# A third layer that mixes rows with its attention ahead of the weight matrix

### Which function is being tuned?

```python
def _L2_gnn_ref(hidden_state, adjacent_matrix, W, a):
    Wh = jnp.einsum('bsi,io->bso', hidden_state, W)
    Wh1 = Wh @ a[:OUT_F, :]
    Wh2 = Wh @ a[OUT_F:, :]
    e = Wh1 + jnp.swapaxes(Wh2, 1, 2)
    e = jax.nn.leaky_relu(e, negative_slope=ALPHA)
    attention = jnp.where(adjacent_matrix > 0.5, e, NEG_INF)
    attention = jax.nn.softmax(attention, axis=1)
    h_prime = jnp.einsum('bst,bto->bso', attention, Wh)
    return jax.nn.elu(h_prime)

h = jnp.maximum(_layernorm(x, axis=-1), 0.0)
x = x + _L0_gnn_ref(h, adj, ...)   # query-key weights, exp, normalised, times values
h = jnp.maximum(_layernorm(x, axis=-1), 0.0)
x = x + _L1_gnn_ref(h, adj, ...)   # two hops through a transition matrix
h = jnp.maximum(_layernorm(x, axis=-1), 0.0)
x = x + _L2_gnn_ref(h, adj, L2_gnn_W, L2_gnn_a)
h = jnp.maximum(_layernorm(x, axis=-1), 0.0)
x = x + _L3_gnn_ref(h, adj, ...)   # one softmax weight per row, times values
```

### Which lines change?

The third layer uses that attention times (rows times W) is (attention times rows) times W. The clipped rows now stand as they are, with rows on the partitions. `gmix2` multiplies them with the attention and thereby turns them too, ScalarE copies the upper part and VectorE makes the lower part of the result, and `wh` comes last and is read for the elu. The factor 1/std goes into the attention. The two scores of each row are no longer columns of the weight product: VectorE multiplies the clipped rows with two rows of scores, which four transposes spread over the partitions once (`score_turn`), and sums. ScalarE clips the rows (`relu2`) where GpSimd centred them. `colrstd3` goes from VectorE to GpSimd. All banks of PSUM and the orders of all engines are new, in all four layers; the two first stores are issued in the other order.

```diff
-            def do_norm2p(p, j):
-                last = pool.tensor_scalar(normed[:, p, j, 0:D], x[:, p, j], float(D), negtotal2[:, p, j:j + 1], ALU.mult, ALU.add)
+            def do_vareps2(p):
+                last = pool.tensor_scalar(vareps2[:, p], squares2[:, p], 1.0 / D, LN_EPS, ALU.mult, ALU.add)
...
             def do_att2(p, j):
-                last = pool.tensor_scalar(att2[:, p, j], att2[:, p, j], suminv2[:, p, j:j + 1], 1.0, ALU.mult, ALU.mult)
+                last = pool.tensor_scalar(att2[:, p, j], att2[:, p, j], suminv2[:, p, j:j + 1], rstd2[:, p, j:j + 1], ALU.mult, ALU.mult)
...
+            def do_relu2(p, j):
+                last = act.activation(normed[:, p, j, 0:D], x[:, p, j], ACT.Relu, bias=negtotal2[:, p, j:j + 1])
...
-            def do_hi2(p):
-                last = act.activation(h_hi[:, p], turn2(p), ACT.Relu)
+            def do_hi2(p, j):
+                last = act.activation(h_hi[:, p, :, N * j:N * (j + 1)], gmix2(p)[:, :, N * j:N * (j + 1)], ACT.Copy)
...
-            def do_wh_cols(p, j):
-                last = act.activation(cols2[:, p, :, j], wh(p)[:, j, D:D + 2], ACT.Identity, scale=rstd2[:, p, j:j + 1])
-            def do_wh_out(p, j):
-                last = act.activation(wh_sb[:, p, j], wh(p)[:, j, 0:D], ACT.Identity, scale=rstd2[:, p, j:j + 1])
...
-            def do_turn2(p, j):
+            def do_gmix2(p, j):
                 for c in range(C):
-                    last = pe.transpose(turn2(p)[:, c, N * j:N * (j + 1)], normed[:, p, j, P * c:P * (c + 1)], ident[:, :])
+                    last = pe.matmul(gmix2(p)[:, c, N * j:N * (j + 1)], normed[:, p, j, P * c:P * (c + 1)], att2[:, p, j], start=True, stop=True)
...
+            def do_score_turn(v):
+                for c in range(C):
+                    last = pe.transpose(score_turn[:, D * v + P * c:D * v + P * (c + 1)], attention_cols[:, 1, c, v:v + 1].broadcast_to([P, P]), ident[:, :])
...
             def do_wh_hi(p, j):
-                last = accumulate(pe, wh(p)[:, j, 0:D + 2], [(h_hi[:, p, :, N * j:N * (j + 1)], w) for w in w_wh], start=True)
+                last = accumulate(pe, wh(p)[:, j], [(h_hi[:, p, :, N * j:N * (j + 1)], w) for w in w_wh], start=True)
...
-            def do_mix2(p, j):
-                last = pe.matmul(mix2(p)[:, j], att2[:, p, j], wh_sb[:, p, j], start=True, stop=True)
...
+            def do_score_col(p, v, j):
+                last = vec.scalar_tensor_tensor(col_terms[v][:, p, j], normed[:, p, j, 0:D], 1.0, score_rows[:, v], ALU.mult, ALU.mult,
+                                                accum_out=cols2_sums[:, p, v, j:j + 1])
+            def do_score_scaled(p):
+                last = vec.tensor_tensor(cols2[:, p], cols2_sums[:, p], rstd2[:, p:p + 1].broadcast_to([P, 2, G]), ALU.mult)
...
             def do_elu_pos(p, j):
-                last = vec.scalar_tensor_tensor(x[:, p, j], mix2(p)[:, j], 0.0, x[:, p, j], ALU.max, ALU.add)
+                last = vec.scalar_tensor_tensor(x[:, p, j], wh(p)[:, j], 0.0, x[:, p, j], ALU.max, ALU.add)
```

More of the change, by code:

```diff
@@ L29 @@
 S_WK, S_WQ, S_BQ, S_A1, S_BK, S_BV1, S_A2, S_VB, S_TERMS, S_COLS = 0, 256, 512, 513, 515, 516, 518, 520, 521, 525
[L32 to L53, removed]
+WARM_BANK = 3
+KQW_BANK = 0
+SMALL0_BANK = 2
+VBIAS_BANK = 4
+SCORE_TURN_BANK = 4
+TURN0_BANK = (6, 3, 3, 3)
+TURN1_BANK = (2, 5, 2, 5)
+GMIX2_BANK = (2, 2, 7, 7)
+TURN3_BANK = (2, 4, 7, None)
+KEYQ_BANK = (7, 0, 7, 4)
+SCORE0_BANK = (6, 0, 7, 0)
+SJROW_BANK = (1, 2, 5, 6)
+TRANST_BANK = (5, 4, 1, 7)
+WH1ROW_BANK = (5, 7, 6, 6)
+W3ROW_BANK = (5, 5, 3, None)
+ADJK_BANK = (3, 4, 4, None)
+VAL0_BANK = (4, 6, 0, 5)
+MIX0_BANK = (1, 1, 1, 4)
+HOP2_BANK = (2, 3, 2, 6)
+HOP10_BANK = (6, 0, 3, 0)
+WH_BANK = (4, 3, 4, 5)
+VQK_BANK = (0, 2, 0, 6)
 QK_BANK = (None, None, None, 6)
-TURN3F_BANK = (None, None, None, 4)
+TURN3F_BANK = (None, None, None, 5)
 ADJKF_BANK = (None, None, None, 6)
-W3ROWF_BANK = (None, None, None, 6)
-SUM3_BANK = (4, 6, 7, None)
-SUM3F_BANK = (None, None, None, 2)
+W3ROWF_BANK = (None, None, None, 4)
+SUM3_BANK = (5, 4, 2, None)
+SUM3F_BANK = (None, None, None, 4)
 def accumulate(pe, out, terms, start=False, stop=False, seeded=False):
@@ L166, in graph_layers_kernel @@
         turn1 = by_half(TURN1_BANK)
-        turn2 = by_half(TURN2_BANK)
+        gmix2 = by_half(GMIX2_BANK)
         turn3 = by_half(TURN3_BANK)
@@ L269, in graph_layers_kernel @@
         s_hop0_t = sem("hop0_t")
-        s_turn2 = sem("turn2")
+        s_gmix2 = sem("gmix2")
         s_wh_lo = sem("wh_lo")
         s_wh1row = sem("wh1row")
-        s_mix2 = sem("mix2")
+        s_score_turn = sem("score_turn")
+        s_score_col = sem("score_col")
+        s_score_scaled = sem("score_scaled")
+        s_vareps2 = sem("vareps2")
         s_turn3 = sem("turn3")
@@ L587, in _ @@
             pool.wait_ge(s_rstd1, 2)
+            do_norm1(1, 1)
             do_norm1(1, 0)
-            do_norm1(1, 1)
+            pool.wait_ge(s_att0_up, 4)
+            do_att0_rest(2)
+            pool.wait_ge(s_aggr1, 6)
+            do_mom1(3)
+            pool.wait_ge(s_mom1, 3)
+            do_rstd1(3)
             pool.wait_ge(s_rowinv1, 1)
@@ L609, in _ @@
             do_trans(1, 0)
[L610 to L616, removed]
+            do_lower_wh()
+            pool.wait_ge(s_square2, 2)
+            do_vareps2(0)
+            pool.wait_ge(s_vareps2, 1)
+            do_rstd2(0)
             pool.wait_ge(s_rowinv1, 3)
@@ L774, in do_elu_exp @@
             def do_elu_exp(p, j):
-                last = act.activation(elu_exp[:, p, j, 0:D], mix2(p)[:, j], ACT.Exp)
+                last = act.activation(elu_exp[:, p, j, 0:D], wh(p)[:, j], ACT.Exp)
                 last.then_inc(s_elu_exp, 1)
@@ L988, in _ @@
+            do_relu2(1, 1)
+            act.wait_ge(s_masked2, 1)
+            do_exp2(0, 0)
+            act.wait_ge(s_masked2, 2)
+            do_exp2(0, 1)
+            act.wait_ge(s_hop1_t, 6)
+            do_hop1_up(2)
+            do_leaky1(3, 1)
+            act.wait_ge(s_leaky1, 8)
+            do_exp1(3)
             act.wait_ge(s_wh1row, 4)
             do_leaky2(1, 0)
+            do_leaky2(1, 1)
+            act.wait_ge(s_gmix2, 2)
+            do_hi2(0, 1)
+            act.wait_ge(s_masked2, 4)
@@ L990, in _ @@
+            do_exp2(1, 0)
+            do_hi2(0, 0)
+            do_exp2(1, 1)
+            act.wait_ge(s_transT, 8)
+            do_transT_up(3)
             act.wait_ge(s_x2, 6)
             do_negtotal2(2)
-            act.wait_ge(s_transT, 8)
-            do_transT_up(3)
-            act.wait_ge(s_mix2, 1)
-            do_elu_exp(0, 0)
-            do_leaky2(1, 1)
+            act.wait_ge(s_negtotal2, 3)
+            do_relu2(2, 0)
+            do_square2(2, 0)
+            do_relu2(2, 1)
             act.wait_ge(s_elu_pos, 1)
@@ L1052, in _ @@
             do_hi3(1)
-            act.wait_ge(s_rstd2, 4)
-            do_wh_cols(3, 0)
-            act.wait_ge(s_wh_lo, 8)
-            do_wh_cols(3, 1)
-            do_qk_out(0, 1)
-            act.wait_ge(s_mix2, 5)
+            act.wait_ge(s_gmix2, 6)
+            do_hi2(2, 0)
+            do_square3(1, 0)
+            do_square3(1, 1)
+            do_hi2(2, 1)
+            act.wait_ge(s_wh1row, 8)
+            do_leaky2(3, 0)
+            do_leaky2(3, 1)
+            act.wait_ge(s_masked2, 7)
@@ L1366, in _ @@
             do_turn0(2, 1)
-            do_val0_hi(3, 1)
+            do_val0_hi(3, 0)
+            do_val0_lo(3, 0)
+            pe.wait_ge(s_x1, 1)
+            pe.wait_ge(s_att0_rest, 2)
+            do_mix0(1, 1)
+            do_val0_lo(3, 1)
             pe.wait_ge(s_keyq_out, 3)
+            do_score0(3, 1)
             do_score0(3, 0)
-            do_val0_lo(3, 0)
-            do_val0_lo(3, 1)
-            pe.wait_ge(s_x1, 1)
+            pe.wait_ge(s_x1, 2)
+            do_mix0(1, 0)
             pe.wait_ge(s_hi0, 4)
-            do_val0_hi(2, 0)
@@ L1410, in _ @@
+            do_sjrow(0, 0)
+            do_hop10_hi(0, 1)
+            pe.wait_ge(s_x1, 5)
+            pe.wait_ge(s_norm1, 3)
+            do_turn1(1, 1)
+            pe.wait_ge(s_norm1, 4)
+            do_turn1(1, 0)
+            do_hop10_lo(0, 1)
+            pe.wait_ge(s_hop2_rest, 1)
             pe.wait_ge(s_att0_rest, 4)
             do_mix0(2, 1)
+            pe.wait_ge(s_leaky1, 2)
             do_mix0(2, 0)
-            pe.wait_ge(s_hop2_cols, 1)
-            pe.wait_ge(s_x1, 6)
-            do_sjrow(0, 0)
@@ L1470, in _ @@
+            pe.wait_ge(s_hop2_cols, 3)
+            do_sjrow(2, 0)
+            do_sjrow(2, 1)
             do_hop2_hi(3, 1)
-            pe.wait_ge(s_hop2_rest, 3)
-            do_sjrow(2, 0)
+            pe.wait_ge(s_attention_columns, 8)
+            do_score_turn(1)
+            do_hop2_lo(3, 1)
             do_hop2_hi(3, 0)
-            pe.wait_ge(s_norm2p, 2)
-            do_turn2(0, 1)
-            pe.wait_ge(s_lo1, 4)
+            pe.wait_ge(s_hop1_rest, 2)
+            do_hop0_t(1, 1)
@@ L1505, in _ @@
```

(195 more changed lines are left out.)

964 lines of the change are left out of this document (402 added, 562 removed).

### What did one profiled run look like?

The page is one execution under the profiler, slowest core; times in us unless marked ns, Lnnn a source line. Parts: engine busy times, 40 slices in busy tenths (PEclk is TensorE's granted clock), DMA queues, the critical chain, the costliest instruction groups (busy, mean ns, idle before and its releaser), DMA issues.

```text
span 90.0 us, 1808 instructions; the slowest of 8 cores (88.5 to 90.0 us)
## 1 busy us (share of the span) xinstructions
PE 84.5 (94%) x586; PEld 77.6 (86%) x586; DVE 62.7 (70%) x247; ACT 60.2 (67%) x191; POOL 52.4 (58%) x100
## 2 busy tenths in 40 slices
PE   5999999789999999999999999999999999899960
PEld 4888998679999988897999899998999998799750
DVE  0137998396996988947669935749569285983890
ACT  5001773759889774276197548999999997999200
POOL 0058877644989677699830395742953915179300
PEclk9999999999999999999999999999999999999999
DMA  0999979897000000000000000000000000000354
GB/s 15 272 223 284 271 122 235 290 282 267 35 0 0 7 7 0 0 0 0 0 0 0 7 0 0 0 0 0 0 4 7 0 0 4 0 0 0 122 174 171
DMA packets 4293, 6.29 MB, mean 70 GB/s; under 512 B 438, under 2 KB 2748, under 8 KB 4284
## 3 DMA queue, kind: packets, MB, share of 16 engines
q1 hardware_dynamic: 4284, 6.19, 24.7%
HBM read 5.14 MB, written 1.05 MB: 69 GB/s over the span
## 4 chain that ended last, share of the span: by engine, by line
PE 70%; DMA 13%; DVE 8%; POOL 3%; SPq 1%; issue 1%; DVEq 1%; ACT 0%; POOLq 0%
PE psum L66 41%; DMA w_value<-value_in 9%; PE psum L1129 7%; DMA x<-x_in 4%; PE psum L1244 3%; PE psum L1189 3%; PE psum L1183 3%; PE psum L1194 2%; PE psum L1229 2%; DVE row_terms L1897 1%; PE psum L1264 1%; PE psum L1260 1%; PE psum L1214 1%; PE psum L1240 1%; PE psum L1249 1%
## 5 line engine op out<-in xcount | busy, mean ns | idle before, releaser
L66 PE MATMUL psum<-w_hi,h_hi 128*128 128x258 f32 (+4 forms) x84 | 26.3, 331 | 0.0
L66 PE MATMUL psum<-w_lo,h_hi 128*128 128x258 f32 (+4 forms) x84 | 24.8, 312 | 0.0
L66 PE MATMUL psum<-w_hi,h_lo 128*128 128x258 f32 (+4 forms) x84 | 19.3, 329 | 0.0
L66 PEld LDWEIGHTS psum<-w_hi,h_hi 128*128 128x128 f32 x84 | 15.9, 189 | 0.8 <-issue 0.3
L66 PEld LDWEIGHTS psum<-w_lo,h_hi 128*128 128x128 f32 x84 | 15.9, 189 | 0.5
L66 PEld LDWEIGHTS psum<-w_hi,h_lo 128*128 128x128 f32 x84 | 12.6, 190 | 0.3
L483 POOL TENSOR_SCALAR normed<-x,negtotal 128x256 f32<-128x256 f32 x8 | 3.9, 500 | 7.8 <-ACT negtotal L738 7.8
L1135 PE MATMUL psum<-ones_r 128*128 128x512 f32 x16 | 6.3, 549 | 1.0 <-DVE ones_r L1687 1.0
L491 POOL TENSOR_SCALAR normed<-x,negtotal 128x256 f32<-128x256 f32 x8 | 3.8, 480 | 5.4 <-ACT negtotal L746 5.4
L1135 PEld LDWEIGHTS psum<-ones_r 128*128 128x128 f32 x16 | 4.4, 280 | 2.0 <-DVE ones_r L1687 1.0
L1731 DVE BATCH_NORM_STATS2 stats<-x 128x6 f32<-128x256 f32 x8 | 3.2, 406 | 3.2 <-DMA x<-x_in 3.2
(11 more groups left out here) (185 smaller groups left out, 267.3 us busy)
## 6 DMA issues: line engine op xcount, KB each, us to landing
x<-x_in SPq DMA_DIRECT2D x4, 256.0 KB, 5.6
y_out<-y SPq DMA_DIRECT2D x8, 128.0 KB, 1.9
w_all<-weights_in SPq DMA_DIRECT2D x1, 770.0 KB, 10.4
w_all<-weights_in SPq DMA_DIRECT2D x1, 642.0 KB, 8.4
w_setup<-setup_in SPq DMA_DIRECT2D x2, 262.5 KB, 4.4
adjT<-adjT_in SPq DMA_DIRECT2D x4, 128.0 KB, 7.6
attention_rows<-attention_in SPq DMA_DIRECT2D x1, 512.0 KB, 7.2
adj<-adj_in SPq DMA_DIRECT2D x4, 128.0 KB, 7.8
```

The lines of the kernel that those rows point to most:

```text
L66: last = pe.matmul(out, a, b, start=(start and n == 0), stop=(stop and n == len(steps) - 1), skip_group_check=seeded)
```

### What were the times without the change?

| what | before |
|---|---|
| measured time | 91.57 us |
| profiled execution | 91.75 us, span 90.0 us |
| spans of the 8 cores | 88.5 to 90.0 us |
| PE busy | 84.5 us, 94%, 586 matmuls |
| DVE busy | 62.7 us, 70% |
| ACT busy | 60.2 us, 67% |
| POOL busy | 52.4 us, 58% |
| chain that ended last | PE 70%, DMA 13%, DVE 8%, POOL 3% |

### What was expected?

TensorE was taken as the bound from 46 to 80 us, busy 33.74 of 34. Its terms, -1.76 + 0.44 + 0 = -1.3 us, with 0.2 us given back, led to 90.5 us, between 89.6 and 91.6.

### Did it help?

New time over old: 1.005, so close to no change.

The changed kernel takes 92.1 us (median of 6 runs, 91.91 to 92.32), the kernel before 91.57 us (6 runs, 91.31 to 91.76). The ratio is 1.005 with a 95% interval of 1.0032 to 1.0068: it is slower by half a per cent. The prediction was 90.5 us.

A forecast was written before the change was run, and what follows sets the result against it.

The forecast's parts named there:

- TensorE's sum: Third layer on TensorE: sixteen transposes gone, -1.76 us, four new ones +0.44, attention product a draw; in all -1.3 us.
- the chain from x to the elu keeps about its length: Each pair's third layer: product, split and weights move behind the softmax at about equal length; 0.2 us of gain given back.
- A saving on TensorE: TensorE from 46 to 80 us: the -1.3 us comes nearly all from a stretch without gaps.
- ScalarE did not get lighter: ScalarE, second bound at 5.94 of 6 us from 64 to 70: forecast to lose scaling and two columns, gain the clip, get lighter.
- The strongest way to the other side: VectorE's sums delay the last pair's scores, TensorE idles before the fourth layer: 92.2 us; slower by over 0.2% got 0.21.

### Why was the prediction wrong?

- **The main cause, as far as the traces show it.** The last pair's chain through the third layer became 1.2 us longer, and TensorE, which should have turned its saving into time, waited instead. From its second layer's x to its third layer's x the last pair needed 12.01 us before and 13.21 us after (means of eight cores). It entered the layer 0.88 us sooner and left it 0.32 us later.
- **TensorE's sum was right.** Sixteen transposes of 0.11 us away, four new ones, and about as much for the product with the attention: -1.3 us was predicted. With each matmul counted by the usual distance from its start to the next one's, TensorE's work in the whole kernel went from 78.3 to 77.0 us, 1.3 us less (an estimate from the traces).
- **The step that failed: "the chain from x to the elu keeps about its length", with 0.2 us given back for it.** The chain has two parts. Its back, from the last pair's attention to its third-layer x, went from 2.83 to 4.51 us: +1.68 us. The kernel before had split the rows and multiplied them with the weights ahead of the softmax, since the scores were two columns of that product; the change puts the product's split (0.66 us on ScalarE, 0.76 us on VectorE) and the weight product behind it, and nothing else of the last pair can go on until they are done. The front, from x to the attention, lost split and weight product and got only 0.48 us shorter (9.18 to 8.70 us). By the same estimate, with the rest of the time called waiting, TensorE waited 1.8 us more than before up to the last pair's x, where the prediction gave 0.2 us: 0.8 us more by the second layer's x (0.3 us of it ahead of 30 us, where the third layer has no part), 0.7 us more in the front, 0.3 us more in the back. The 1.37 us by which the last attention came sooner are not the saving arriving in full: 2.8 us less work stood ahead of that point, 1.3 us of it saved and 1.4 us postponed.
- **What is not shown.** The 4.5 us of the back stood in every kernel that kept this structure (4.51 or 4.52 us with the bias taken off ScalarE, with narrow sums, with other orders, with filler on TensorE, with a narrow clip and square, with the old order at the end), so none of these tests it. When the elu read the product with the attention directly, with TensorE's work left in place, the back took 3.01 us; but the front then took 10.25 us and the kernel 96.35 us, through waits that this edit brought. So the loss is located by the traces and was not undone in a time. How much of it is the longer back and how much the waits ahead of it stays open.
- **A saving on TensorE was priced one to one.** Eight transposes less in the kernel before, 0.88 us, brought 0.43 us by the median (interval 0.05 to 0.7 us) and 0.54 us by the mean span of the cores. TensorE's windows were full there, but so were ScalarE's (5.90 and 5.89 us of 6 from 58 to 70 us). So even without what the change adds, its 1.3 us could hardly have come in full.
- **ScalarE did not get lighter.** It has 30.23 us from 46 to 80 us where it had 30.14. The clip, which I had not priced, takes 499 ns and the square now 498 where the square of before took 418, because both carry a bias for each row. The Trainium skill, "ScalarE: Activation LUTs", section "What ACT_TABLE_LOAD costs", states about 93 ns for each such operand; the runs agree, with 499 ns with it and 407 ns without. It weighed little: without the bias the kernel took 91.92 us, 0.2 us less, and with clip and square of the last pair on a quarter of the columns 92.19 us, no gain. Yet in the changed kernel the chain that ended last runs over ScalarE from 64.23 to 69.26 us, where it had stayed on TensorE before. With the bias away the chain was back on TensorE from 65.07 us, and 0.2 us was all that this brought.
- **The strongest way to the other side had nearly the right time, 92.2 us, by a wrong mechanism.** It held that the sums on VectorE delay the last pair's scores. With sums over 64 of 256 columns, 3.2 us less on VectorE, the kernel took 92.33 us. VectorE is busy 29.25 us of 34 from 46 to 80 us, and shortening the sums did not bring the last attention sooner (from x to attention 8.69 us with them narrow, 8.70 us with them whole).
- **What is left.** By the traces the last instruction comes 0.62 us later (89.21 to 89.83 us), against 0.53 us by the medians; 0.32 us of it is there at the last pair's x, 0.30 us comes behind it. The 0.30 us is not settled; with TensorE and VectorE in the old order at the end the kernel took 92.17 us. One transpose moved earlier and two squares moved later gave 92.75 us; whether another order of the whole could hide the longer back is open.

### What carries over to other kernels?

When a reordering of products saves work on the engine that looks full, add up separately what now stands behind the last softmax (or whatever the last tile waits for), in durations from the trace. In this kernel that part had too little beside it to hide in, and a front 0.48 us shorter did not pay for a back 1.68 us longer. Follow the last tile through both traces at three or four points, and count at each point how much of the full engine's work has been started. A point that comes sooner by as much as the saving can be work that was only put off: here 1.4 of 2.8 us was. And where two engines are both at 98% in a stretch, don't count a saving on one of them in full: here about half of 0.88 us came, and only a run with that saving alone tells for another kernel.

### What was not expected of the hardware?

In one changed kernel TensorE did the third layer's weight products of the last two pairs ahead of time, from rows that lay ready, and the elu read the product with the attention instead. It took 100.05 us: TensorE ran out of work and its clock fell. The waits of TensorE in that kernel, slowest core:

```profile
PE psum L1217 <- POOL leaky L503: 2.9, 1, 2.9
PE psum L1254 <- DVE w_terms L1815: 2.4, 1, 2.4
```

and its windows around them (the clock is the third number from the right):

```profile
70.00:76.00 6.00, 4.91 (x37) 4.54 (x35) 4.45 (x23) 3.67 (x17) 0.97 (x2) 1.00 0.00 0
76.00:79.00 3.00, 1.15 (x8) 1.18 (x9) 0.30 (x3) 0.97 (x6) 1.71 (x4) 0.90 0.00 0
79.00:82.00 3.00, 1.14 (x6) 0.95 (x5) 2.17 (x10) 1.75 (x7) 0.23 (x1) 0.50 0.01 3
82.00:84.00 2.00, 1.45 (x7) 1.45 (x8) 0.73 (x6) 1.16 (x5) 0.71 (x2) 0.50 0.00 0
84.00:87.00 3.00, 2.74 (x10) 2.34 (x9) 1.41 (x3) 2.10 (x9) 2.08 (x5) 0.50 0.00 0
87.00:90.00 3.00, 3.00 (x19) 2.82 (x17) 0.76 (x3) 1.11 (x4) 1.55 (x2) 0.73 0.00 0
90.00:94.00 4.00, 4.00 (x33) 3.75 (x32) 2.90 (x19) 2.15 (x9) 1.29 (x2) 1.00 0.21 70
```

TensorE's wait of 2.9 us ended at 77.85 us. From 79 us on the granted clock is 0.50, which is 1.2 of 2.4 GHz. It stays there to 87 us, while TensorE is again busy 2.74 of 3 us in the last of these windows. Weight products of 384 columns start 0.32 us apart there and 0.18 us apart ahead of the wait:

```profile
74.03 0.34 PE L66 MATMUL psum<-w_hi,h_hi 128*128 128x384 f32 x1
74.21 0.34 PE L66 MATMUL psum<-w_lo,h_hi 128*128 128x384 f32 x1
...
85.27 0.52 PE L66 MATMUL psum<-w_lo,h_hi 128*128 128x384 f32 x1
85.59 0.52 PE L66 MATMUL psum<-w_hi,h_hi 128*128 128x384 f32 x1
```

The Trainium skill, "TensorE: Matmul & The Clock Gate", section "What's actually happening", tells of a gate that passes half of the clock's pulses when the array has been idle; this trace agrees, with the clock at 0.50 behind the waits. It explains a part of why an edit that should have saved 1 us cost 8: the last attention was ready at 77.61 and not at 73.68 us, and that was not the clock, since the stretch from the last pair's x to its attention was 12.4 us on every core, whether the clock had fallen by 77 us (on two cores) or only from 78 us on. From the attention to the next x the clock shows: 3.9 us on the three cores that did the eight products with the attention at 0.50, 3.0 us on the four that did them at 1.00, before their clock fell. From there to the end it took 16.3 us against 11.6, at the low clock and with another wait of 2.4 us. In both profiled kernels of the comparison the clock was full or nearly full (means of 0.987 to 1.000 on every core), so it has no part in the measured loss.
